# Attention and routing operands in PSUM, with the stages spread over six steps

**Trace summary.** One profiled execution on the slowest core, in us unless ns is written; L12 is line 12 of the kernel. 1 busy time (PEld: TensorE's weight loads), 2 busy tenths in 40 slices (PEclk: granted clock), 3 DMA queues, 4 the chain that ended last, 5 costly groups with the idle time before them and its releaser, 6 DMA issues.

```text
span 299.5 us, 3887 instructions
## 1 busy us (share of the span) xinstructions
PE 255.4 (85%) x1077; PEld 194.1 (65%) x1077; DVE 169.9 (57%) x341; ACT 134.5 (45%) x211; POOL 168.3 (56%) x128
## 2 busy tenths in 40 slices
PE   5253889599399985999769997999999999999993
PEld 1222376487277764777548875787877878778772
DVE  5899956838965399544996438231533233223333
ACT  3442033293325833267334764254535635454421
POOL 5090100666445664466546776385878678786730
PEclk9956889989879995799979998899999999999999
DMA  6926000006005060140502314413250605430002
GB/s 200 291 76 158 0 2 0 0 1 165 14 0 158 0 175 2 27 131 0 158 0 64 94 46 114 102 57 87 73 146 12 160 12 146 101 126 0 0 2 71
DMA packets 39326, 22.23 MB, mean 74 GB/s; under 512 B 34192, under 2 KB 37264, under 8 KB 39312
## 3 DMA queue, kind: packets, MB, share of 16 engines
q1 hardware_dynamic: 38464, 21.63, 26.6%
q10 hardware_dynamic: 848, 0.43, 0.6%
HBM read 21.01 MB, written 1.05 MB: 74 GB/s over the span
## 4 chain that ended last, share of the span: by engine, by line
PE 58%; DVE 24%; issue 11%; DMA 2%; POOL 2%; ACT 1%; SPq 0%; DVEq 0%; POOLq 0%; ACTq 0%
PE bank L632 35%; PE bank L650 6%; PE bank L651 6%; PE bank L654 6%; DVE rest L943 2%; DMA x_sb<-in_x_dram 2%; DVE num L845 2%; DVE t_sb L977 2%; DVE den L845 2%; DVE state L840 2%; DVE den L856 2%; DVE state L838 1%; DVE t_sb L983 1%; DVE parts L939 1%; PE bank L639 1%
## 5 line engine op out<-in xcount | busy, mean ns | idle before, releaser
L323 POOL TENSOR_TENSOR wlo<-raw,whi 128x768 fp32r<-128x768 f32 x48 | 97.3, 2030 | 13.1 <-ACT whi L455 13.1
L348 POOL TENSOR_TENSOR t_lo<-t_sb,t_hi 128x512 fp32r<-128x512 f32 x47 | 61.0, 1297 | 72.6 <-ACT t_hi L481 72.6
L632 PE MATMUL bank<-h_hi,whi 128*128 128x512 f32 x192 | 82.9, 432 | 9.4 <-DVE t_sb L983 9.4
L977 DVE TENSOR_TENSOR t_sb<-bank,s_sb 128x512 f32<-128x512 f32 x48 | 33.2, 691 | 91.2 <-ACT s_sb L476 57.7
L481 ACT ACTIVATE t_hi<-t_sb 128x512 fp32r<-128x512 f32 x48 | 30.3, 631 | 111.1 <-DVE t_sb L983 111.1
L632 PE MATMUL bank<-h_lo,whi 128*128 128x512 f32 x192 | 79.0, 412 | 0.0
L632 PE MATMUL bank<-h_hi,wlo 128*128 128x512 f32 x192 | 78.9, 411 | 0.0
L455 ACT ACTIVATE whi<-raw 128x768 fp32r<-128x768 f32 x48 | 52.6, 1099 | 10.0 <-PE bank L654 6.7
L632 PEld LDWEIGHTS bank<-h_hi,whi 128*128 128x128 f32 x192 | 37.8, 197 | 19.1 <-DVE t_sb L983 11.2
L632 PEld LDWEIGHTS bank<-h_hi,wlo 128*128 128x128 f32 x192 | 38.0, 198 | 9.3
L632 PEld LDWEIGHTS bank<-h_lo,whi 128*128 128x128 f32 x192 | 37.9, 197 | 8.0
(11 more groups left out here) (113 smaller groups left out, 214.3 us busy)
## 6 DMA issues: line engine op xcount, KB each, us to landing
raw<-in_L_ffn_w_gate_dram SPq DMA_DIRECT2D x16, 384.0 KB, 3.9
raw<-in_L_ffn_w_up_dram SPq DMA_DIRECT2D x16, 384.0 KB, 4.9
raw<-in_L_ffn_w_down_dram SPq DMA_DIRECT2D x16, 384.0 KB, 5.0
out_dram<-x SPq DMA_DIRECT2D x4, 256.0 KB, 3.5
x_sb<-in_x_dram SPq DMA_DIRECT2D x1, 512.0 KB, 7.0
ctx_tile<-in_ctx_dram SPq DMA_DIRECT2D x4, 128.0 KB, 4.4
x_sb<-in_x_dram SPq DMA_DIRECT2D x1, 256.0 KB, 3.2
ctx_sb<-in_ctx_dram SPq DMA_DIRECT2D x1, 256.0 KB, 4.7
```

What stands on the lines that cost most here:

```text
L323: pool.tensor_tensor(split_view(wlo, slot, part), raw_parts(slot, part), split_view(whi, slot, part).bitcast(F32), ALU.subtract).then_inc( ...
L348: pool.tensor_tensor(t_lo[k % 2][:], t_sb[:], t_hi[k % 2][:].bitcast(F32), ALU.subtract).then_inc(t_lo_ready, 1)
L632: last = nc.tensor.matmul(ps[:], up_weight(w, slot, part, k, j), h[:, k, tokens], start=(i == 0), stop=(i == len(terms) - 1))
L977: nc.vector.tensor_tensor(t1_sb[:], w_ps[:], s_sb[:], ALU.mult).then_inc(t1_ready, 1)
```

**Old kernel.**

| | before |
|---|---|
| median of 3 runs | 302.23 us |
| the profiled execution's own time | 300.93 us |
| its span in the profile | 299.5 us |
| TensorE matmuls busy (PE) | 255.4 us, 85% |
| VectorE (DVE) busy | 169.9 us, 57% |
| GpSimd (POOL) busy | 168.3 us, 56% |
| ScalarE (ACT) busy | 134.5 us, 45% |
| chain that ended last | PE 58%, DVE 24%, issue 11% |

**Computes.**

```python
# attention, with k = layernorm(x) and v = ctx, per channel, over t:
#   y_t = (sum_{s<t} decay * e^{k_s} v_s + e^{u+k_t} v_t) / (the same sum without v)
x = x + wkv(w, u, layernorm(x), ctx)            # w = -exp(...), decay e^{w} per step
h = layernorm(x)                                 # 1024 tokens x 256
probs = softmax(h @ gate_w)                      # 32 experts
w, sel = top_k(probs, 8);  w = w / w.sum()
# each expert takes its first C = 512 tokens (capacity):
g = h @ w_gate[e];  u = h @ w_up[e]              # 256 -> 96
out[t] += w[t, e] * ((silu(g) * u) @ w_down[e])  # 96 -> 256
x = x + out
```

**Change tried.** Logits, routing weights and the remainder of the weights stay in PSUM; the attention's weighted keys and values, numerators and denominators too, written in place where the transposed inputs were. ScalarE computes the exponentials twice, once to SBUF and once to PSUM, and applies the normalisations, with the offset (minus mean times rstd) that GpSimd makes by one more small instruction; VectorE did them before. The attention's sums run on S columns per row with the first column handled by itself, where S+1 columns with a seed stood. On VectorE, one attention stage is cut in two (steps 2 and 3) and the low part of h moves from step 0 to step 1. The gate and up projections share a ring of three PSUM banks, with other waits. On TensorE, the logits and the transposes of the weights' parts go behind the down projection of their step. The rows of the projections are dealt out in runs of 32 instead of every third, and `w_down` is loaded by three DMAs per group instead of one.

```diff
-        y_ps, g_ps, u_ps, w_ps = bank[0:2], (bank[2], bank[6]), bank[3], bank[4]
+        y_ps, w_ps = bank[0:2], bank[4]
+        ring = (bank[2], bank[3], bank[6])
+        def g_ps(k):
+            return ring[2 * k % 3]
+        def u_ps(k):
+            return ring[(2 * k + 1) % 3]
...
+        den_ps = [pairs(ps, n) for ps, n in zip(k_ps, (NT, NT, 1))]
+        num_ps = [pairs(ps, n) for ps, n in zip(v_ps, (NT, NT, 1))]
+        wts = [ps.rearrange("p (n e) -> p n e", e=E) for ps in logits_ps]
+        rest = [first_rest, bank[7][:, 448:448 + E].rearrange("p (n e) -> p n e", e=E)]
...
-                return r.rearrange("p (k m j) -> p k j m", k=KT, j=GT)
+                return r.rearrange("p (n j q) -> p j n q", j=GT, q=QI)
...
-                sp.dma_start(raw[slot][:, 2:3, :], wd_dram[:, bass.ds(group, 1), :]).then_inc(raw_landed[slot], 16)
+                for j in range(GT):
+                    sp.dma_start(raw[slot][:, 2, j * C:(j + 1) * C], wd_dram[experts, :, j, :]).then_inc(raw_landed[slot], 16)
...
+                chain.link(pool.tensor_tensor(rstd[u.slot][:], var[u.slot][:], neg_half[:, 0:u.tiles], ALU.pow))
+                pool.tensor_tensor(offset[u.slot][:], neg_mean[u.slot][:], rstd[u.slot][:], ALU.mult).then_inc(rstd_ready, 1)
...
             def exps(u):
+                for to in (keys[u.slot], den_ps[u.slot]):
+                    for k in range(KT):
+                        rows = slice(k * per, (k + 1) * per)
+                        last = nc.scalar.activation(to[:, rows, :], den_ps[u.slot][:, rows, :], ACT.Exp, bias=shift[:, k:k + 1])
+                    if to is keys[u.slot]:
+                        last.then_inc(weights_ready, 1)
                 last.then_inc(keys_ready, 1)
+            def norm_apply(u, to, src, ready, norm):
+                act.wait_ge(rstd_ready, norm + 1)
+                for t in range(u.tiles):
+                    tile = u.tile + t
+                    last = nc.scalar.activation(to[u.slot][:, t, :], src[:, bass.ds(tile, 1), :] if u.slot == 2 else src[:, tile, :],
+                                                ACT.Identity, bias=offset[u.slot][:, t:t + 1], scale=rstd[u.slot][:, t:t + 1])
+                last.then_inc(ready, 1)
...
-                ps, ready = ((g_ps[odd], g_ready), (u_ps, u_ready))[part]
-                if part == 1:
-                    pe.wait_ge(t_ready, n + 1)
-                elif not isinstance(n, int) or n >= 2:
-                    pe.wait_ge(s_ready, n - 1)
+                ps, ready = ((g_ps(j), g_ready), (u_ps(j), u_ready))[part]
+                if part == 0 and (not isinstance(n, int) or n >= 2):
+                    pe.wait_ge(t_ready, n)
+                elif part == 1 and (not isinstance(n, int) or n >= 1):
+                    pe.wait_ge(s_ready, n)
...
-                    if back and k == 1:
-                        logits(routed)
...
-                    if back and k == 5:
-                        turn_parts(routed)
...
                         turn_h(back)
+                    if back and k == 1:
+                        logits(routed)
+                    if back and k == 5:
+                        turn_parts(routed)
...
+                weighed = chain.add(nc.vector.tensor_tensor(p, keys[s][:], p, ALU.mult))
+                q_done = chain.add(nc.vector.tensor_tensor_scan(flat(state[s][:, 1]), flat(by_decay), flat(q), 0.0, ALU.mult, ALU.add))
+                chain.wait(weighed)
+                p_done = chain.add(nc.vector.tensor_tensor_scan(flat(state[s][:, 0]), flat(by_decay), flat(p), 0.0, ALU.mult, ALU.add))
...
             def turn(half, it, front, back, routed, first_turn=False):
-                beside = {0: [(stats_x, front), (h_low, back), (norm_x, front)],
-                          1: [(largest, routed)], 2: [(choose, routed)], 3: [(recur_and_invert, front)],
-                          4: [(mix, front), (weigh, routed)], 5: [(add_mixed, front), (norm_h, front)]}
+                beside = {0: [(stats_x, front)], 1: [(h_low, back), (largest, routed)],
+                          2: [(choose, routed), (begin_sums, front)], 3: [(end_sums, front)],
+                          4: [(mix, front), (weigh, routed)], 5: [(add_mixed, front)]}
```

More of the change, by code:

```diff
@@ L112, in program @@
         gain = sb("gain", [P, KT])
-        factors = [sb(f"factors{i}", [P, n * BPT * KT, SP1]) for i, n in enumerate((NT, 1))]
+        factors = [sb(f"factors{i}", [P, n * BPT * KT, S]) for i, n in enumerate((NT, 1))]
         gate_sb = sb("gate_sb", [P, KT, E])
@@ L133, in program @@
         var, rstd = sets("var", lambda n: [P, n]), sets("rstd", lambda n: [P, n])
+        neg_mean, offset = sets("neg_mean", lambda n: [P, n]), sets("offset", lambda n: [P, n])
         normed = sets("normed", lambda n: [P, n, C])
[L135 to L138, removed]
+        normed_h = [*normed[:2], sb("normed_tile", [P, 1, C])]
+        keys = sets("keys", lambda n: [P, n * PAIRS, S])
+        state = sets("state", lambda n: [P, 2, n * PAIRS, S])
+        inv = sets("inv", lambda n: [P, n * PAIRS, S])
         mixed = sets("mixed", lambda n: [P, KT * n * P])
@@ L142, in route_sets @@
             return [sb(f"{name}{i}", shape(n), dt) for i, n in enumerate((HT, 1))]
-        expd, replaced, rank, wts, rest = (
-            route_sets(name, lambda n: [P, n, E]) for name in ("expd", "replaced", "rank", "wts", "rest"))
+        replaced = route_sets("replaced", lambda n: [P, n, E])
+        first_rest = sb("first_rest", [P, HT, E])
+        rank = sb("rank", [P, 1, E])
         top, neg_max = route_sets("top", lambda n: [P, n, TOP]), route_sets("neg_max", lambda n: [P, n])
@@ L234, in split_view @@
             if part < 2:
-                return v.rearrange("p (k j m) -> p k j m", k=KT, j=GT)
+                return v.rearrange("p (j n q) -> p j n q", j=GT, q=QI)
             return v
         def up_weight(w, slot, part, k, j):
-            at = k * GF + j * P
+            at = (j * KT + k) * P
             return w[slot][:, part, at:at + P]
@@ L329, in power @@
                 pool.wait_ge(var_ready, norm + 1)
-                pool.tensor_tensor(rstd[u.slot][:], var[u.slot][:], neg_half[:, 0:u.tiles], ALU.pow).then_inc(rstd_ready, 1)
+                if u.slot == 2 and u is not early:
+                    if norm is u.first_norm:
+                        pool.wait_ge(h_normed, u.n)
+                    else:
+                        pool.wait_ge(k_normed, u.n + 1)
+                chain.link(pool.tensor_tensor(rstd[u.slot][:], var[u.slot][:], neg_half[:, 0:u.tiles], ALU.pow))
+                pool.tensor_tensor(offset[u.slot][:], neg_mean[u.slot][:], rstd[u.slot][:], ALU.mult).then_inc(rstd_ready, 1)
             def keep_low(u):
@@ L364, in _ @@
             with pool.Fori(0, TURNS - 1) as it:
+                chain.enter(it, 2)
                 turn(0, it, later(it + 3), later(it + 2))
+            chain.leave(TURNS - 1)
             turn(0, TURNS - 1, None, later(TURNS + 1))
@@ L398, in exps, with norm_x, norm_h @@
                 act.wait_ge(k_turned if u.slot < 2 else v_turned, u.n + 1)
[L399 to L403, removed]
-                last.then_inc(keys_ready, 1)
+                per = u.tiles * BPT
+                for to in (keys[u.slot], den_ps[u.slot]):
[4 more added lines that the diff above has]
+                        last.then_inc(weights_ready, 1)
+                last.then_inc(keys_ready, 1)
+            def norm_apply(u, to, src, ready, norm):
[5 more added lines that the diff above has]
+                last.then_inc(ready, 1)
+            def norm_x(u):
+                act.wait_ge(x_landed[u.slot], 32 if u.slot == 0 else 16)
+                norm_apply(u, normed, x_sb, k_normed, u.first_norm)
+            def norm_h(u):
+                norm_apply(u, normed_h, x1, h_normed, u.second_norm)
             def invert():
@@ L409, in invert @@
                     act.wait_ge(den_ready, u.n + 1)
-                    chain.link(nc.scalar.activation(inv[u.slot][:], den[u.slot][:], ACT.Ln))
+                    chain.link(nc.scalar.activation(inv[u.slot][:], den_ps[u.slot], ACT.Ln))
                     nc.scalar.activation(inv[u.slot][:], inv[u.slot][:], ACT.Exp, scale=-1.0).then_inc(inv_ready, 1)
@@ L459, in _ @@
             for u in first_units:
+                norm_x(u)
+            for u in first_units:
                 exps(u)
+            norm_x(early)
             act.wait_ge(gate_landed, 16)
@@ L468, in _ @@
             for u in first_units:
+                norm_h(u)
+            for u in first_units:
                 take_h(u)
@@ L484, in all_exps @@
                 def all_exps():
+                    if front:
+                        exps(front)
                     if back:
                         route_exps(routed)
-                    if front:
-                        exps(front)
                     fetch_silu(it * 2)
-                beside = {2: all_exps}
+                beside = {1: lambda: take_h(back), 2: all_exps}
```

(113 more changed lines are left out.)

38 lines of the change are left out of this document (17 added, 21 removed).

**Forecast.** TensorE's waits for VectorE's chain and its lowered clock were taken to bound 62 to 192 us, at most 27 us to be had. Sum: 302 - 17 (there) - 3 (start) = 282 us, range 271 to 293.

**Effect.** The kernel now needs 9.2% less time.

The kernel after takes 274.46 us (median of 4 runs, 272.6 to 275.09) where the kernel before took 302.04 in the same comparison: a ratio of 0.908, 95% interval 0.902 to 0.915, or 27.6 us less. All medians here are over every execution of a kernel; without single executions more than 1.5% above their kernel's fastest, three medians of the experiments would be lower (280.55 us in place of 282.0, 281.71 in place of 282.02, 299.94 in place of 300.26).

A forecast was written before the change was run, and what follows sets the result against it.

The forecast's parts named there:

- the first half: 62 to 192 us, attention and routing beside the experts: at most 27 us to be had, some 17 expected back.
- this cause: VectorE's slow pieces read SBUF only and run while GpSimd splits weights; TensorE waits for VectorE's chain, 9.4 and 6.5 us.
- the second half: 192 to 295 us, TensorE busy 102.29 of 103 us at full clock, matmuls unchanged: no gain counted.
- the start: Before 62 us: the same kind of delay, taken as 3 us of gain.
- The term for VectorE: At least 3.5 us off VectorE in each turn, likelier 5, on the waited path of three or four turns.
- The ring of three banks: Lets the second projection start before t_sb is read; counted within the some 17 us expected back.
- the even spread: VectorE's stages spread evenly over the steps; counted within the some 17 us expected back.
- The risk named: ScalarE is waited for, PSUM operands cost VectorE as much, each turn grows a microsecond: 306 us; over 1% slower 0.04.

**Why the prediction was right.**

**The main cause.** In the kernel before, VectorE's instructions with two operands in SBUF, and its casts and normalisations from SBUF, stood still until GpSimd's running instruction ended, and TensorE waited for that chain in the first half. A subtraction of 32 columns took 1.98 us because GpSimd's weight split ended 1.93 us after it started; with its operand in PSUM it takes 0.20. With the operands in PSUM, the normalisations on ScalarE and the new layout (weight rows in runs of 32, `w_down` in three loads), but the old schedule (banks of the projections, places of the stages, TensorE's order), the kernel took 282.0 us against 302.45: 20 of the 27.6 us. TensorE's wait for the product `t_sb` fell from 9.4 us to 1.1 there, and the one of 6.5 us for the parts of the routing weights was gone. The layout by itself gave 2.5 of these 20 us (300.26). With GpSimd's weight split cut to 32 columns and VectorE's program left as it was, the kernel before took 284.37 us, and the subtraction 0.19 us in three of four cases.

The prediction named this cause, but only in part: it had the slow instructions run beside GpSimd's split of the weights. The cast and the slow scan stood behind its other instruction, the split of `t_sb`, and stayed slow (912 and 1,728 ns) when only the weight split was cut.

The Trainium skill states this as a rule: "SBUF — State Buffer", section "Who interferes with whom", says that a VectorE instruction with two SBUF inputs contends with a GpSimd instruction that reads SBUF, that a cast or a `tensor_scalar` contends in its two-port mode, that the first to issue holds the shared ports for its whole length, and that one with at most one SBUF input outside these modes does not contend. The trace agrees: the subtraction with two SBUF inputs ended 0.05 us and the cast from SBUF 0.04 us after the GpSimd split that ran; with one input in PSUM they took 0.20 and 0.19 us beside such a split.

**Where the time would come from: right.** The prediction counted nothing in the second half, where TensorE was busy 102.29 of 103 us; it gave 0.4 us, which the layout alone gave too. It put the gain into the first half, where TensorE was idle and its granted clock lower. Of the 21.5 us won there, 12.8 are idle time and 8.7 busy time, at a clock of 0.96 instead of 0.90.

**The size: too small by 8 us.** It took 17 us for the first half and 3 for the start; they gave 21.5 and 5.3. The term for VectorE, 3.5 to 5 us in each of three or four turns, held: with everything but the schedule the four turns were shorter by 3.3, 4.8, 4.8 and 4.2 us, 17.1 in all, of which the layout, for which the sum had no term, gave 0.9 by itself. That is already the 17 us in which the schedule was to be included; the schedule gave 4.4 us more in the first half on top. The start was taken too small: with the old schedule too it was 3.9 us shorter, at a clock of 0.82 where it had been 0.83. The remaining 1.4 us go with a start at clock 1.00 in the one profiled execution of the kernel after, and no run settles their cause; its other three executions had lower mean clocks (0.953 to 0.960 against 0.979) and took 272.6 to 275.09 us around its 274.06. Putting the normalisations back on VectorE cost 7.6 us (282.02 against 274.46), because the wait for rstd comes back as well as the slow instruction.

**The ring of three banks: wrong by itself.** The prediction counted it as help, since the second projection need not wait for `t_sb`. Alone on the kernel before it cost 1.1% (304.55 us against 301.81): the 9.4 us of that wait vanished, and TensorE waited 13.2 us instead of 6.5 for the parts of the routing weights and 6.3 for the attention's result. It moved the wait to the next products of the same late chain. With the even spread and with the small products behind the down projection, the whole schedule gave 7.6 us by itself (294.85 us) and 4.4 to 7.5 on top of the rest, so the ring alone is not what gives it; stages and order were not run apart, nor the schedule without the ring.

**The risk named: it did not decide.** ScalarE was feared as the new brake, with a microsecond more in each turn. TensorE does wait longer for the normalised tile, 7.4 us for ScalarE's where it was 4.1 for VectorE's, but no turn grew: the four took 40.0, 36.8, 35.2 and 31.4 us before and 36.2, 28.9, 28.9 and 27.8 after.

**What stays open.** The PSUM operands were not run alone. Of 27.6 us the schedule, the normalisations and the layout account for about 7.5, 7.6 and 2.5, so some 10 are left for them, an estimate that holds if the parts add up. Nor was the clock held fixed: 8.7 of the 21.5 us in the first half are shorter busy time of TensorE at a higher granted clock, and whether that follows from the shorter waits was not tested apart.

**What to carry to other kernels.**

When an instruction is several times longer than its twin, lay it beside the other engines' timeline: if it ends where another's instruction ends, it may have stood still, and shortening the other's instruction is the test of that. While GpSimd works through SBUF, give VectorE's two-operand work one operand in PSUM, and let ScalarE have the elementwise passes over SBUF. Taking away one wait of an in-order engine gained nothing here while the chain behind its next wait was late; free the chain first, then spread its stages.

**What the runs showed of the hardware.**

The length of such a wait is set by GpSimd's instruction and not by VectorE's: the subtraction of 32 columns took 1.98 us behind a weight split, 1.29 behind a split of `t_sb`, and 0.19 where the weight split was cut to 32 columns. The profile counts the standing still as busy time: with the same program VectorE was busy 94.45 us in the first half before and 78.45 with the weight split cut. Nor is it tied to one instruction: with the stages moved, the first scan of the pair took 1,677 ns and the second 1,198, where before it was 693 and 1,727.
